# Two recurrent weight matrices of a GRU kept as two f16 parts instead of three bf16 parts, on one core

## The chip, the core and the metric

The kernel runs on one core of a Trainium2 chip. Times are device microseconds. A core has TensorE (matrix products, reading SBUF and writing PSUM), VectorE, ScalarE and GpSimd (element-wise work), and SyncE, whose queue issues most transfers here. Each engine works off its own list of instructions in order; engines wait for each other through semaphores. What is measured is the whole kernel, from input in device memory to output in device memory.

## What is computed

Shapes: x is 64 x 64 x 256 (batch, time, features), the condition 64 x 256. The first layer is an attention over two keys, one learned and one from the condition; its result is added to x. The second layer is a GRU over the 64 time steps with a conditioning term, and its result is added again.

```python
x = x + attention(x, cond)            # two keys per head, so its softmax is a sigmoid
vz = cond @ C_z + b_z                 # vr, vh alike
xz = x @ W_z                          # xr, xh alike, for all time steps
def step(h, xs):
    z = sigmoid(xzt + h @ U_z + vz)
    r = sigmoid(xrt + h @ U_r + vr)
    hh = tanh(xht + r * h @ U + vh)   # (r * h) @ U
    return (1 - z) * h + z * hh
x = x + scan(step)                    # h starts at zero
```

U_z, U_r and U are 256 x 256 in f32. The kernel calls the gates Z, R and C (C is the candidate hh).

## The kernel before

**Layout.** Features lie on the 128 partitions in two blocks (m for outputs, k for inputs, KC = 2), the batch of 64 along the free dimension. One step of one gate is therefore a 128 x 128 weight against 64 columns, for each pair (m, k).

**Precision.** A product in f32 is put together from cheaper ones. The projections x @ W of four time steps (a group, GS = 4) are made at once: W and x each in a high and a low part, three passes for each (m, k), 12 passes of 256 columns for a gate and group (project, L383). The recurrent products use f16 parts of h (h16) and of r*h (rh16), two each, against parts of U (u_part): three bf16 parts for R and C, two f16 parts for Z. recur(g, par, v, n, ...) (L389) multiplies part n of the moving side with the first `len(u_part[g]) - n` parts of U. So R and C have 3 passes with the high half of h and 2 with the low half for each (m, k), 20 matmuls a step each; Z has 2 and 1, 12 a step. All gates are summed up in PSUM at a scale: R and C at H_SCALE = 2^10, Z at a scale that the kernel finds from the largest absolute value in U_z, so that its parts fit f16. ScalarE takes the scale out again when it applies sigmoid or tanh: as a constant for R (L554) and C (L570), through `unscale[:, 0:1]`, one f32 a partition, for Z (L559).

**A time step.** TensorE (group, L408) does R with the first half of h (k = 0), Z likewise, R with the second half, then R with the two low halves (this releases r_pre[0] and then r_pre[1]), and the rest of Z. While ScalarE and VectorE make r and r*h, it transposes the result of the step before (L427) and does some passes of C's projection for the following group (WHILE_RH). Then come C's products with rh16 in the same order: high half k = 0, high half k = 1, low halves (c_pre). While tanh and the new h are made, it does 6 to 8 more passes of projections (WHILE_H). In the last group there is no following group and no such filling.

VectorE cuts h and r*h in in_parts (L697): for k = 0 the high half as soon as its input is there (L705), then the whole in f32 (L704), then the high half for k = 1 (L705), then the two low halves as whole minus high half (L709). Each of the four pieces releases its semaphore, and TensorE's weight loads wait for them one by one.

In the first two steps of a group ScalarE and VectorE also split x for the group after the next (L507, L659), and in some steps ScalarE writes the gates' constant terms into PSUM (seed, L526) and copies finished output (copy_pair, L540).

**Before the loop.** The attention runs over four slices of 16 time steps. For each, TensorE makes the scores (L345), ScalarE the sigmoid (L503), VectorE masks it (mask, L635) and TensorE multiplies (L361). VectorE's list goes, in program order: maximum of |U_z| (L619), small copies, its copies of slice 0, then the scale's chain (L671 to L679: u_pow, unscale, scale, u_scale), three scalings of vcond (L682), then the first mask. GpSimd takes the maximum over the partitions (partition_all_reduce, L761), then makes the parts of W and U, gate after gate, R, C, Z (from L763 on); TensorE waits for all of them (w_split) ahead of its first projection. SyncE's queue issues the loads in the order of the program (L235 to L248): small inputs, conditioning weights, W_q and W_proj, U_z, slice 0 of x, then W_r, U_r, W, U, slice 1 of x, W_z, and the rest of x.

Of the kernel before, what the change touches and what calls it, by code (L numbers as in the profile page):

```python
# [39 lines left out]
P = 128  # L40
# [16 lines left out]
def build(nc, x, condT_vectors, consts, W_qT, W_kv, W_proj, W_z, U_z, C_z, W_r, U_r, C_r, W, U, C_, out):  # L57
# [8 lines left out]
    with ExitStack() as ctx:  # L66
# [3 lines left out]
        def sem(name):  # L70
            return ctx.enter_context(nc.semaphore(name))
# [19 lines left out]
        u_part = {g: [sb(f"u{g}_{n}", [P, KC, D], F16 if g == Z else BF16) for n in range(2 if g == Z else 3)]  # L91
                  for g in (Z, R, C)}
# [28 lines left out]
        u_max = sb("u_max", [P, 1])  # L121
        u_top = sb("u_top", [P, 1])
        u_pow = sb("u_pow", [P, 1])
        u_scale = sb("u_scale", [P, 1])
        scale = sb("scale", [P, 1])
        unscale = sb("unscale", [P, 1])
# [10 lines left out]
        uz_in = sem("uz_in")  # L137
# [86 lines left out]
        @block.sync  # L224
        def _(sp):
            def weights(src, dst, arrived):
                sp.dma_start(dst[:], src.rearrange("(k p) n -> p k n", p=P)).then_inc(arrived, 16)

            def load_x(s):
                for q in range(2):  # L230
                    src = x[:, s * TS:(s + 1) * TS, :].rearrange("b (i q) d -> q b i d", q=2)[q]
                    sp.dma_start(xn[q * B:(q + 1) * B, s % 2], src).then_inc(x_in[s], 16)


            sp.dma_start(small[:], condT_vectors).then_inc(small_in, 16)  # L235
            sp.dma_start(cst[:], consts).then_inc(small_in, 16)
            for g, w in ((R, C_r), (Z, C_z), (C, C_)):
                weights(w, w_cond[g], cond_w_in)
            weights(W_qT, wqT, attn_in)
            weights(W_proj, wp, attn_in)  # L240
            weights(U_z, w_rec[Z], uz_in)
            load_x(0)
            for g, w, u in ((R, W_r, U_r), (C, W, U)):
                weights(w, w_in[g], gate_in[g])
                weights(u, w_rec[g], gate_in[g])
            load_x(1)
            weights(W_z, w_in[Z], gate_in[Z])
            for s in range(2, SLICES):  # L248
                sp.wait_ge(turn_ready, 4 * (s - 1))
                load_x(s)  # L250
            with sp.Fori(0, T // 2) as pair:
                sp.wait_ge(o_ready, pair + 1)
                dst = out.rearrange("b (i q) d -> q b i d", q=2)[:, :, bass.ds(pair, 1)]
                sp.dma_start(dst.rearrange("q b i d -> q b (i d)"),
                             turned_back[:, bass.ds(pair, 1), :].rearrange("p i d -> p (i d)")
                             ).then_inc(out_done, 16)
            sp.wait_ge(out_done, 16 * T // 2)
# [218 lines left out]
        def _(act):  # L476
# [55 lines left out]

            act.wait_ge(v_ready, 2)
# [11 lines left out]
            def group(grp, par, first=False, last=False):  # L545
                for v in range(GS):
# [4 lines left out]
                    if not (first and v == 0):  # L551
                        for m in range(KC):
                            act.wait_ge(r_pre[m], one_more)
                            nc.scalar.activation(r_g[:, m], gate(R, m, par, v), ACT.Sigmoid,  # L554
                                                 scale=1 / H_SCALE).then_inc(r_ready[m], 1)
                    if v == 0 and not (first or last):
# [3 lines left out]
                                         scale=unscale[:, 0:1]).then_inc(z_ready, 1)  # L560
# [7 lines left out]
                    for m in range(KC):  # L568
                        act.wait_ge(c_pre[m], one_more)
                        nc.scalar.activation(c_g[:, m], gate(C, m, par, v), ACT.Tanh,  # L570
                                             scale=1 / H_SCALE).then_inc(c_ready[m], 1)
# [13 lines left out]
        def _(dve):  # L585
# [17 lines left out]
            for n, rows in enumerate((slice(0, 2), slice(2, 4))):  # L603
# [4 lines left out]
                for o in (2 * n, 2 * n + 1):  # L608
# [9 lines left out]
            dve.wait_ge(uz_in, 16)  # L618
            nc.vector.tensor_reduce(u_max[:], w_rec[Z][:].rearrange("p k n -> p (k n)"), mybir.AxisListType.X,  # L619
                                    ALU.max, apply_absolute_value=True).then_inc(u_max_ready, 1)  # L620
# [48 lines left out]

# [11 lines left out]
            for g in range(3):  # L681
                i = nc.vector.tensor_scalar(vcond[:, g], vcond[:, g],  # L682
                                            scale[:, 0:1] if g == Z else H_SCALE, None, ALU.mult)
# [66 lines left out]
        def _(pool):  # L750
# [3 lines left out]
            def after(i):  # L754
# [5 lines left out]
            pool.wait_ge(u_max_ready, 1)  # L760
            nc.gpsimd.partition_all_reduce(u_top[:], u_max[:], P, bass.bass_isa.ReduceOp.max  # L761
                                           ).then_inc(u_top_ready, 1)
            for g in (R, C, Z):  # L763
                pool.wait_ge(gate_in[g], 16 if g == Z else 16 * 2)
                if g == Z:
                    pool.wait_ge(scale_ready, 4)
                    nc.gpsimd.tensor_scalar(w_rec[g][:], w_rec[g][:], u_scale[:, 0:1], None, ALU.mult)
                after(nc.gpsimd.tensor_scalar(w_in[g][:], w_in[g][:], scale[:, 0:1] if g == Z else H_SCALE,
                                              None, ALU.mult))
                after(copy(w_hi[g][:], w_in[g][:]))  # L770
                tt(w_lo[g][:], w_in[g][:], w_hi[g][:].bitcast(F32), ALU.subtract).then_inc(w_split, 1)
                for part in u_part[g][:-1]:
                    after(copy(part[:], w_rec[g][:]))
                    if part is u_part[Z][0]:
                        tt(u_part[g][-1][:], w_rec[g][:], part[:], ALU.subtract).then_inc(w_split, 1)
                    else:
                        after(tt(w_rec[g][:], w_rec[g][:], part[:], ALU.subtract))
                if g != Z:
                    copy(u_part[g][-1][:], w_rec[g][:]).then_inc(w_split, 1)
# [39 lines left out]
```

## Time and profile before

| | us |
|---|---|
| median of 3 runs | 277.58 |
| lowest and highest run | 272.81, 279.74 |
| span of the profiled execution (first to last instruction) | 268.9 |
| TensorE busy | 252.9 (94%) |
| VectorE busy | 193.2 (72%) |
| ScalarE busy | 131.5 (49%) |
| GpSimd busy | 23.1 (9%) |

The profiled execution has no time of its own beside its span; the runs shown lie 3.9 to 10.8 us above the span. Busy time of TensorE is that of matmul records, which overlap: a matmul of 64 columns is recorded with 193 ns and the next one starts much earlier. In the profile PE is TensorE, PEld its weight loads, DVE is VectorE, ACT is ScalarE, POOL is GpSimd, SPq the transfers that SyncE issues. L370 is the line of all matmuls that add to a gate; their tiles tell them apart (h or rh on the moving side for recurrent products, x_hi and x_lo for projections).

### The profile page before, as it was taken

How to read it: one execution, taken by the hardware profiler on the slowest of the kernel's cores; microseconds unless marked ns; L12 is line 12 of the kernel's file. 1: busy time of each engine (PE TensorE's matmuls, PEld its weight loads, DVE VectorE, ACT ScalarE, POOL GpSimd, SP SyncE). 2: the span in 40 equal slices, each digit the busy share in tenths (PEclk: the TensorE clock that was granted, in tenths of full speed). 3: DMA queues.
4: the chain of work that ended last, by engine and by line, in shares of the span. 5: the costliest groups of instructions: out<-in, count | busy, mean ns of one | idle time of the engine just before them, and what ended most of it. 6: DMA issues, size and time to landing. Idle time of an engine off the chain costs nothing.

```text
span 268.9 us, 11140 instructions
## 1 busy us (share of the span) xinstructions
PE 252.9 (94%) x4358; PEld 233.3 (87%) x4358; DVE 193.2 (72%) x977; ACT 131.5 (49%) x487; POOL 23.1 (9%) x27
## 2 busy tenths in 40 slices
PE   8899999999999999999999999999999999999760
PEld 4899999999898989898999999898989898989640
DVE  2438746755787888878787878787887878787760
ACT  1048244463646463746464555646463746464330
POOL 0019994000000000000000000000000000000000
PEclk9999999999999999999999999999999999999995
DMA  7999650000000100000000000000000000000001
GB/s 215 256 251 203 141 93 2 0 4 0 2 28 22 30 18 27 18 24 19 19 19 19 19 19 21 19 25 18 25 18 27 18 24 19 19 19 19 22 24 38
DMA packets 12223, 12.16 MB, mean 45 GB/s; under 512 B 432, under 2 KB 12208, under 8 KB 12208
## 3 DMA queue, kind: packets, MB, share of 16 engines
q1 hardware_dynamic: 11664, 11.42, 17.8%
q10 hardware_dynamic: 544, 0.52, 0.6%
q8 instruction: 11, 0.18, 0.3%
q14 instruction: 4, 0.03, 0.1%
HBM read 7.75 MB, written 4.19 MB: 44 GB/s over the span
## 4 chain that ended last, share of the span: by engine, by line
PE 85%; DVE 5%; ACT 3%; issue 2%; DMA 2%; SPq 1%; DVEq 0%; ACTq 0%
PE ps L370 68%; PE ps L361 5%; PE ps L345 3%; PE ps L427 2%; PE ps L320 2%; DMA w_cond<-in_L_cond_C 2%; DVE rh L705 2%; ACT r_g L554 2%; PE ps L290 1%; PE ps L281 1%; PE ps L303 1%; ACT nproj L488 1%; DVE xT L652 1%; PE ps L298 1%; DVE w1m L638 1%
## 5 line engine op out<-in xcount | busy, mean ns | idle before, releaser
L370 PE MATMUL ps<-h,u 128*128 128x64 f16 x2016 | 71.2, 193 | 2.2 <-DVE h L705 2.2
L370 PEld LDWEIGHTS ps<-h,u 128*128 128x128 bf16 x2016 | 63.8, 98 | 6.4 <-DVE h L705 2.5
L370 PE MATMUL ps<-rh,u 128*128 128x64 f16 x1260 | 58.8, 194 | 2.8 <-DVE rh L705 2.6
L370 PEld LDWEIGHTS ps<-rh,u 128*128 128x128 bf16 x1260 | 46.2, 98 | 13.6 <-issue 5.0
L370 PE MATMUL ps<-x_hi,w_lo 128*128 128x256 f32 x192 | 52.3, 294 | 0.0
L370 PE MATMUL ps<-x_hi,w_hi 128*128 128x256 f32 x192 | 51.6, 301 | 0.0
L554 ACT ACTIVATE r_g<-ps 128x64 f32<-128x64 f32 x126 | 21.5, 222 | 59.0 <-PE ps L370 57.3
L705 DVE TENSOR_TENSOR rh<-r_g,hs 128x64 f16<-128x64 f32 x126 | 28.0, 222 | 23.1 <-ACT r_g L554 22.3
L370 PE MATMUL ps<-x_lo,w_hi 128*128 128x256 f32 x192 | 40.6, 294 | 0.0
L570 ACT ACTIVATE c_g<-ps 128x64 f32<-128x64 f32 x128 | 21.9, 223 | 34.0 <-PE ps L370 34.0
L726 DVE SCALAR_TENSOR_TENSOR zc<-z_g,c_g 128x64 f32<-128x64 f32 x128 | 23.1, 222 | 19.5 <-ACT c_g L570 19.5
L370 PEld LDWEIGHTS ps<-x_hi,w_lo 128*128 128x128 f32 x192 | 36.9, 192 | 0.0
L370 PEld LDWEIGHTS ps<-x_hi,w_hi 128*128 128x128 f32 x192 | 35.7, 192 | 0.2 <-ACT ps L528 0.2
L528 ACT COPY ps<-vcond 128x512 f32<-128x512 f32 x50 | 29.4, 591 | 2.0 <-DVE xT L652 1.4
L370 PEld LDWEIGHTS ps<-x_lo,w_hi 128*128 128x128 f32 x192 | 30.0, 192 | 0.0
L705 DVE TENSOR_TENSOR h<-zc,keep 128x64 f16<-128x64 f32 x126 | 27.5, 218 | 0.0
L559 ACT ACTIVATE z_g<-ps,unscale 128x128 f32<-128x128 f32 x64 | 23.6, 369 | 1.6 <-PE ps L370 1.1
L709 DVE TENSOR_TENSOR rh<-rh,rh 128x64 f16<-128x64 f32 x126 | 22.3, 218 | 0.0
L709 DVE TENSOR_TENSOR h<-hs,h 128x64 f16<-128x64 f32 x126 | 22.2, 218 | 0.0
L427 PE MATMUL ps<-cst,y 128*128 128x128 f32 x62 | 19.0, 307 | 0.0
L722 DVE SCALAR_TENSOR_TENSOR keep<-z_g,hs 128x128 f32<-128x128 f32 x64 | 18.2, 284 | 1.1 <-ACT z_g L559 1.1
L739 DVE SCALAR_TENSOR_TENSOR y<-hs,xT 128x128 f32<-128x128 f32 x64 | 18.2, 285 | 0.0
(69 smaller groups left out, 271.6 us busy)
## 6 DMA issues: line engine op xcount, KB each, us to landing
xn<-in_x SPq DMA_DIRECT2D x8, 512.0 KB, 9.0
out<-turned_back SPq DMA_DIRECT2D x32, 128.0 KB
wkv<-in_L_cond_W_kv ACTq DMA_DIRECT2D x2, 256.0 KB, 3.8
w_cond<-in_L_cond_C_r SPq DMA_DIRECT2D x1, 256.0 KB, 4.3
w_cond<-in_L_cond_C_z SPq DMA_DIRECT2D x1, 256.0 KB, 4.6
w_cond<-in_L_cond_C SPq DMA_DIRECT2D x1, 256.0 KB, 5.1
wqT<-in_W_qT SPq DMA_DIRECT2D x1, 256.0 KB, 5.4
wp<-in_L_cond_W_proj SPq DMA_DIRECT2D x1, 256.0 KB, 5.7
```

Source lines behind the costliest of these rows:

```text
L361: i = mm(bank[:, :, gl * GB:(gl + 1) * GB], nproj[:, gh * 4 + gl, m * P:(m + 1) * P], w1m[:, gh * 4 + gl], start=(gl == 0), stop=True, ski ...
L370: return mm(dst, lhsT, rhs, start=False, stop=False, skip_group_check=True)
L427: i = nc.tensor.transpose(ps[:, YT_BANK, (v % 2) * P:(v % 2 + 1) * P], y[:, (v // 2 + 1) % 2, v % 2].rearrange("p t b -> p (t b)"), ident)
L528: nc.scalar.copy(gate_both(g, par, 0, GS).rearrange("p k (t b) -> p k t b", t=GS), vcond[:, g].rearrange("p k (u b) -> p k u b", u=1).broa ...
L554: nc.scalar.activation(r_g[:, m], gate(R, m, par, v), ACT.Sigmoid, scale=1 / H_SCALE).then_inc(r_ready[m], 1)
L559: nc.scalar.activation(z_g[:], gate_both(Z, par, v), ACT.Sigmoid, scale=unscale[:, 0:1]).then_inc(z_ready, 1)
L570: nc.scalar.activation(c_g[:, m], gate(C, m, par, v), ACT.Tanh, scale=1 / H_SCALE).then_inc(c_ready[m], 1)
L705: nc.vector.tensor_tensor(parts[0][:, k], a[:, k], b[:, k], op).then_inc(parts_ready[0][k], 1)
L709: nc.vector.tensor_tensor(parts[1][:, k], whole[:, k], parts[0][:, k], ALU.subtract).then_inc(parts_ready[1][k], 1)
L722: nc.vector.scalar_tensor_tensor(out=keep[:], in0=z_g[:], scalar=1.0, in1=prev, op0=ALU.subtract, op1=ALU.mult)
L726: nc.vector.scalar_tensor_tensor(out=zc[:, k], in0=z_g[:, k], scalar=H_SCALE, in1=c_g[:, k], op0=ALU.mult, op1=ALU.mult).then_inc(zc_ready ...
L739: nc.vector.scalar_tensor_tensor(out=y[:, slot, :, v % 2], in0=now, scalar=1 / H_SCALE, in1=xT[:, :, bass.ds(t, 1), :].rearrange("p k t b ...
```

## The change

U_r and U are split as U_z was: scaled by a power of two so that the largest value fits, then cut into two f16 parts. The scale's tiles get three columns, one for each gate. The maxima of the three matrices are taken one after another on VectorE, behind its copies of slice 0, and one all-reduce of GpSimd takes all three columns. GpSimd waits for the scales ahead of its work on the first gate. The loads of the three U's now stand together, behind slice 0 of x, and the W's behind them. ScalarE loads the three values of `unscale` into registers once, ahead of its first seed, and its sigmoids and tanh take their scale from these registers. recur is unchanged: with two parts for R and C it makes 2 + 1 passes for each (m, k), 12 matmuls a step in place of 20.

```diff
-        u_part = {g: [sb(f"u{g}_{n}", [P, KC, D], F16 if g == Z else BF16) for n in range(2 if g == Z else 3)]
-                  for g in (Z, R, C)}
+        u_part = {g: [sb(f"u{g}_{n}", [P, KC, D], F16) for n in range(2)] for g in (Z, R, C)}
...
-            weights(U_z, w_rec[Z], uz_in)
             load_x(0)
-            for g, w, u in ((R, W_r, U_r), (C, W, U)):
+            for g, u in ((Z, U_z), (R, U_r), (C, U)):
+                weights(u, w_rec[g], u_in[g])
+            for g, w in ((R, W_r), (C, W)):
                 weights(w, w_in[g], gate_in[g])
-                weights(u, w_rec[g], gate_in[g])
             load_x(1)
...
+            act.wait_ge(scale_ready, 2)
+            unscale_of = []
+            for g in range(3):
+                reg = act.alloc_register(f"unscale{g}")
+                act.reg_load(reg, unscale[0:1, g:g + 1].bitcast(I32))
+                unscale_of.append(reg)
+
             act.wait_ge(v_ready, 2)
...
-                                                 scale=1 / H_SCALE).then_inc(r_ready[m], 1)
+                                                 scale=unscale_of[R]).then_inc(r_ready[m], 1)
...
-                                         scale=unscale[:, 0:1]).then_inc(z_ready, 1)
+                                         scale=unscale_of[Z]).then_inc(z_ready, 1)
...
-                                             scale=1 / H_SCALE).then_inc(c_ready[m], 1)
+                                             scale=unscale_of[C]).then_inc(c_ready[m], 1)
...
-            dve.wait_ge(uz_in, 16)
-            nc.vector.tensor_reduce(u_max[:], w_rec[Z][:].rearrange("p k n -> p (k n)"), mybir.AxisListType.X,
-                                    ALU.max, apply_absolute_value=True).then_inc(u_max_ready, 1)
             dve.wait_ge(pe_prep, 4)
...
-
+            for g in (Z, R, C):
+                dve.wait_ge(u_in[g], 16)
+                nc.vector.tensor_reduce(u_max[:, g:g + 1], w_rec[g][:].rearrange("p k n -> p (k n)"),
+                                        mybir.AxisListType.X, ALU.max,
+                                        apply_absolute_value=True).then_inc(u_max_ready, 1)
             dve.wait_ge(u_top_ready, 1)
...
             for g in range(3):
                 i = nc.vector.tensor_scalar(vcond[:, g], vcond[:, g],
-                                            scale[:, 0:1] if g == Z else H_SCALE, None, ALU.mult)
+                                            scale[:, g:g + 1], None, ALU.mult)
...
-            pool.wait_ge(u_max_ready, 1)
+            pool.wait_ge(u_max_ready, 3)
             nc.gpsimd.partition_all_reduce(u_top[:], u_max[:], P, bass.bass_isa.ReduceOp.max
                                            ).then_inc(u_top_ready, 1)
+            pool.wait_ge(scale_ready, 4)
             for g in (R, C, Z):
-                pool.wait_ge(gate_in[g], 16 if g == Z else 16 * 2)
-                if g == Z:
-                    pool.wait_ge(scale_ready, 4)
-                    nc.gpsimd.tensor_scalar(w_rec[g][:], w_rec[g][:], u_scale[:, 0:1], None, ALU.mult)
-                after(nc.gpsimd.tensor_scalar(w_in[g][:], w_in[g][:], scale[:, 0:1] if g == Z else H_SCALE,
-                                              None, ALU.mult))
+                pool.wait_ge(gate_in[g], 16)
+                nc.gpsimd.tensor_scalar(w_rec[g][:], w_rec[g][:], u_scale[:, g:g + 1], None, ALU.mult)
+                after(nc.gpsimd.tensor_scalar(w_in[g][:], w_in[g][:], scale[:, g:g + 1], None, ALU.mult))
...
-                for part in u_part[g][:-1]:
-                    after(copy(part[:], w_rec[g][:]))
-                    if part is u_part[Z][0]:
-                        tt(u_part[g][-1][:], w_rec[g][:], part[:], ALU.subtract).then_inc(w_split, 1)
-                    else:
-                        after(tt(w_rec[g][:], w_rec[g][:], part[:], ALU.subtract))
-                if g != Z:
-                    copy(u_part[g][-1][:], w_rec[g][:]).then_inc(w_split, 1)
+                after(copy(u_part[g][0][:], w_rec[g][:]))
+                tt(u_part[g][1][:], w_rec[g][:], u_part[g][0][:], ALU.subtract).then_inc(w_split, 1)
```

## Rows read from the trace of the kernel before

**Rows 1.** Stage table: stretch, its length, busy time (instructions) per engine, clock, DMA

```profile
core 0: us, PE busy (x) PEld busy (x) DVE busy (x) ACT busy (x) POOL busy (x), PEclk, DMA share, GB/s
110.76:249.35 138.59, 136.69 (x2734) 126.68 (x2731) 111.29 (x638) 75.55 (x296) 0.00 (x0) 1.00 0.07 21
249.35:258.65 9.30, 6.77 (x165) 5.63 (x162) 7.02 (x42) 3.42 (x16) 0.00 (x0) 1.00 0.10 29
```

**Rows 2.** Chain that ended last, in order of time: start, length, what

```profile
57.36 2.87 PE ps L370 x24
...
251.58 0.85 PE ps L370 x20
...
252.99 0.85 PE ps L370 x16
...
255.55 0.23 ACT r_g L554
...
258.65 0.23 ACT r_g L554
```

**Rows 3.** Timeline, VectorE in one late step: start, length, instruction, count, idle before

```profile
251.30 0.22 DVE L705 TENSOR_TENSOR h<-zc,keep 128x64 f16<-128x64 f32 x1
...
251.78 0.35 DVE L709 TENSOR_TENSOR h<-hs,h 128x64 f16<-128x64 f32 x2
...
253.19 0.35 DVE L709 TENSOR_TENSOR rh<-rh,rh 128x64 f16<-128x64 f32 x2
```

**Rows 4.** Timeline, TensorE: an unbroken R and Z block; two matmuls after a wait

```profile
119.46 0.93 PE L370 MATMUL ps<-h,u 128*128 128x64 f16 x26
...
251.58 0.23 PE L370 MATMUL ps<-h,u 128*128 128x64 f16 x2 [0.73 <-DVE h L705]
```

**Rows 5.** Groups by line and shape: count, busy us, mean ns, idle before

```profile
L370 PE MATMUL ps<-h,u 128*128 128x64 f16 x2016 | 71.2, 193 | 2.2 <-DVE h L705 2.2
...
L528 ACT COPY ps<-vcond 128x512 f32<-128x512 f32 x50 | 29.4, 591 | 2.0 <-DVE xT L652 1.4
...
L559 ACT ACTIVATE z_g<-ps,unscale 128x128 f32<-128x128 f32 x64 | 23.6, 369 | 1.6 <-PE ps L370 1.1
...
L554 ACT ACTIVATE r_g<-ps 128x64 f32<-128x64 f32 x126 | 21.5, 222 | 59.0 <-PE ps L370 57.3
...
L542 ACT COPY turned_back<-ps 128x256 f32 x28 | 10.3, 369 | 0.0
...
L542 ACT COPY turned_back<-ps 128x256 f32<-128x256 f32 x4 | 1.5, 368 | 1.3 <-PE ps L470 1.3
```

**Rows 6.** Timeline, VectorE before the loop

```profile
11.15 0.68 DVE L619 TENSOR_REDUCE u_max<-w_rec 128x1 f32<-128x512 f32 x1
...
22.28 0.14 DVE L671 TENSOR_SCALAR u_pow<-u_top 128x1 int32<-128x1 int32 x1
...
22.91 0.68 DVE L682 TENSOR_SCALAR vcond<-vcond,scale 128x128 f32<-128x128 f32 x1
...
25.88 1.34 DVE L638 TENSOR_TENSOR w1m<-w,cst 128x512 f32<-128x512 f32 x1 [1.04 <-ACT w L503]
...
51.39 1.42 DVE L659 TENSOR_TENSOR x_lo<-xT,x_hi 128x256 fp32r<-128x256 f32 x4
```

**Rows 7.** Timeline, GpSimd before the loop

```profile
11.96 0.38 POOL L761 PARTITION_ALL_REDUCE u_top<-u_max  x1 [11.53 <-DVE u_max L619]
19.39 1.53 POOL L768 TENSOR_SCALAR w_in<-w_in 128x512 f32<-128x512 f32 x1 [7.04 <-issue]
...
36.14 1.55 POOL L767 TENSOR_SCALAR w_rec<-w_rec,u_scale 128x512 f32<-128x512 f32 x1
...
42.01 1.16 POOL L775 TENSOR_TENSOR u<-w_rec,u 128x512 f16<-128x512 f32 x1
```

**Rows 8.** Timeline, ScalarE ahead of the loop

```profile
54.62 0.59 ACT L528 COPY ps<-vcond 128x512 f32<-128x512 f32 x1
...
63.55 0.34 ACT L554 ACTIVATE r_g<-ps 128x64 f32<-128x64 f32 x2 [2.57 <-PE ps L370]
```

More of the change, by code:

```diff
@@ L120, in build @@
         rh16 = [sb(f"rh16_{n}", [P, KC, B], F16) for n in range(2)]
[L121 to L126, printed above, removed]
+        u_max = sb("u_max", [P, 3])
+        u_top = sb("u_top", [P, 3])
+        u_pow = sb("u_pow", [P, 3])
+        u_scale = sb("u_scale", [P, 3])
+        scale = sb("scale", [P, 3])
+        unscale = sb("unscale", [P, 3])
         keep = sb("keep", [P, KC, B])
@@ L136, in build @@
         gate_in = [sem("gate_in_z"), sem("gate_in_r"), sem("gate_in_c")]
-        uz_in = sem("uz_in")
+        u_in = [sem("u_in_z"), sem("u_in_r"), sem("u_in_c")]
         cond_w_in = sem("cond_w_in")
```

## The prediction

> **What bounds the kernel now.** I read the stage table first. Nearly all of the span is the loop over 64 time steps, in which TensorE's records fill the time at granted clock 1.00, the 2.4 GHz level [rows 1]. That looks like a TensorE bound, yet the last four steps, which have no projections for a following group to fill in, show 6.77 us of TensorE in 9.30 [rows 1] and are hardly shorter. So I went to the chain of waits for these four. The reset gates of two steps start at 255.55 and 258.65: a step takes 3.10 with TensorE idle a quarter of it [rows 2]. Over the whole loop the first reset gate starts at 63.55 and the last at 258.65, 62 steps, 195.10 us, 3.147 each [rows 2, 8]. Two limits lie close together: a chain of 3.10 through all engines, and about 0.05 that full TensorE work adds to it.
>
> What makes the 3.10 is in VectorE's list for one step. The state h leaves VectorE in four pieces: two high halves (L705) and, after the whole h, two low halves (L709). The first piece starts at 251.30, the last ends at 251.78 + 0.35 = 252.13 [rows 3]. TensorE starts the R block at 251.58; its first 20 matmuls, at whose end r's first half may run, take 0.85 [rows 2]. Unbroken they would take less: 26 matmuls in 0.93, of which 0.19 is the last one's own length, give a pitch of 0.030 [rows 4, 5], and the first pitch after a wait is 0.23 - 0.19 = 0.04 [rows 4]. So 0.04 + 18 x 0.030 + 0.19 = 0.77; 0.08 of the 0.85 is waiting for VectorE. Read backwards: low half there at 252.13, release 0.05, then two matmuls, 0.04 apart, the second 0.19 long: 252.41, against 251.58 + 0.85 = 252.43. The C block is built alike: last low half of r*h at 253.19 + 0.35 = 253.54, two matmuls, 253.82, against 252.99 + 0.85 = 253.84 [rows 2, 3]. **The reader is to see** that VectorE's cutting of h and of r*h, and not the count of matmuls, sets when sigmoid and tanh may start; only the matmuls behind the last piece count.
>
> **The loop, part by part.** R and C go from 3 + 2 passes per (m, k) to 2 + 1, so each from 20 to 12 matmuls a step: 16 fewer, 0.48 us of TensorE at 0.030. By TensorE alone that would be 62 x 0.48 = 29.8 us. I don't count that, since the chain stays. What stays of it: behind the last piece of h there is one matmul instead of two before r's first half, 0.04; behind the last piece of r*h the same, 0.04. New chain 3.10 - 0.08 = 3.02.
>
> Does the fill still make TensorE late? Today it comes so late that a step takes 3.147 on average; of its lateness 0.08 is swallowed by the wait for the low half, so it is about 0.08 + 0.05 = 0.13. After the change two matmuls fewer follow c's first half, so it is about 0.07 late. It may be later than that: the new R block has 14 matmuls up to r's first half, 0.04 + 12 x 0.030 = 0.40, and the low half comes 0.60 after h's first piece (252.18 - 251.58); 0.20 of lateness is free. So the loop goes to 62 x 3.02 = 187.2, a gain of 7.9. Ahead of the first reset gate TensorE works off the first group's projections without a gap, so there six matmuls fewer count in full, 0.18; in the last step the C block alone gives 0.04. Together 8.1. That weights are f16 now costs nothing: the 26 matmuls of pitch 0.030 mix R's bf16 and Z's f16 parts [rows 4].
>
> **The scale from a register.** Two activations a step lie on the chain (first halves of r and c). No row shows an activation with a register operand. From below: z_g takes its scale through a pointer now, 369 ns for 128 columns, r_g has a constant, 222 for 64 [rows 5]. Copies on the same engine cost (591 - 369) / 256 = 0.87 ns a column, so 64 columns are 56 ns and the pointer is 369 - 222 - 56 = 91. If a register counts as a constant, r and c stay at 222 and z, which is off the chain, gets 91 shorter: no change in the sum. From above: it costs what the pointer costs, 91 each, 62 x 0.182 = 11.3 us. I take the lower end: the 28 copies of turned_back inside the loop have their address from a register and take 369 ns, the 4 outside have it as a constant and take 368 [rows 5]. The Trainium skill, "ScalarE: Activation LUTs", section "What ACT_TABLE_LOAD costs", gives about 93 ns for each pointer operand, which agrees with the 91 here; it gives no price for a register, and by its pointer price the sum would turn into a loss.
>
> **The prologue.** Three maxima in place of one move from 11.15, where VectorE was idle, to behind its last copy of slice 0, where the scale's chain began at 22.28 [rows 6]. Behind them on VectorE wait u_pow and three more small operations, three scalings of vcond and the first mask, for which TensorE waits. The inputs are there: GpSimd has used W_r at 19.39 [rows 7], and the U's now stand on SyncE's queue where W_r, U_r and W stood. 22.28 + 3 x 0.68 = 24.32; 0.13 to GpSimd and 0.38 of all-reduce [rows 7]: 24.83; the four small operations took 22.28 to 22.91 [rows 6], so 25.46. The vcond scalings overlapped GpSimd work before; now GpSimd is idle there. I take 0.2 to 0.3 each, 26.2 against the mask's start at 25.88 [rows 6]: 0.3 late. Ends: 0, if the maxima overlap a little and the mask, which took 1.34 beside GpSimd [rows 6], runs alone; above, three scalings at 0.68 as u_max plus an all-reduce three times as long, some 2.4.
>
> GpSimd itself: after the all-reduce it did nothing for 7.04 us that the profile explains, from 12.34 to 19.39 [rows 7]. I read that as loading its code, and it moves along: restart at 24.8 + 7.0 = 31.8. All three gates now take Z's path, which ran from 36.14 to 42.01 + 1.16 = 43.17, 7.03 [rows 7]; three are 21.1, done at 52.9. TensorE needs the parts at 57.36 [rows 2]: hidden, with 4.4 to spare. The Trainium skill, "GPSIMD Engine Reference", section 2.1, speaks against the move: the first call after a reload pays about 6 us that no instruction shows. By it GpSimd would be done at 51.8, and the sum would be the same. What isn't free: GpSimd's last subtraction (1.16) now runs at about 51.7, beside VectorE's x_lo at 51.39, which is followed by the mask that TensorE waits for [rows 6, 7]. Between 0 and 1.16; I take half, 0.6.
>
> Register loads: three on ScalarE, between its last softmax and the seed at 54.62 of 0.59; TensorE's start at 57.36 leaves 2.1 [rows 2, 8]. No row shows such a load. Ends: nothing, and the one stall of this trace that a fetch by a sequencer may explain, GpSimd's 7.04 [rows 7], 4.9 beyond the cover. I take nothing: three words are little, and that stall stands behind a change of code. The Trainium skill, "Runtime: NRT & Kernel Launch", section "Instruction fetch mechanics", has about 200 ns a register, which would be hidden too. The reordered loads only bring x's first slice forward and cost nothing.
>
> **Sum.** -8.1 + 0.3 + 0.6 = -7.2. The profiled execution's span is 268.9, so 261.7 after; the page gives no time of its own beside the span. The runs shown lie 3.9 to 10.8 above that span, and I move their median: 277.58 - 7.2 = **270.4**.
>
> **Rivals.** (1) *A register scale costs like a pointer.* Place: r and c on the chain. Price +11.3: 281.7, slower than before; it decides from 7.2 / 124 = 58 ns per activation. For: it is the only row of a scale that isn't a constant. Against: loop copies with register addresses cost nothing extra. (2) *It costs something smaller,* 10 to 45 ns: 271.6 to 276.0. (3) *The chain stays at 3.10*, because another engine closes it: the first two steps of each group also carry x_lo on VectorE and x_hi on ScalarE. Then only 62 x 0.047 = 2.9 and 0.2 are gained, and 277.58 - 3.1 + 0.9 = 275.4. For: VectorE's list is dense; against: the gaps of a plain step [rows 3]. (4) *GpSimd comes last in the prologue.* It decides from a restart later than 36.2; a reload twice as long (14.1) would end at 60.0, +2.6: 273.0. (5) *The granted clock falls* to the 1.2 GHz level as TensorE idles more. Against: the last four steps kept 1.00 with TensorE busy 6.77 of 9.30 [rows 1]. With the pitch doubled the loop alone would lose tens of us.
>
> **How the numbers follow.** My forecast 0.62; (1) 0.08; (2) 0.10; (3) 0.10; (4) 0.08; (5) 0.02. Its own range: 269.5 with a free prologue, 273.1 with both its costs at the top; medians of so few runs that lie 272.81 to 279.74 widen this to 266 downward. The range must reach into (2) to (4): 266 to 277. Two per cent, about what a measurement of this kernel tells from no change, is 5.6 us: faster means below 272.0. That is nearly all of my forecast (0.56) and a little of (2): 0.58. Slower by over 2% is above 283.1: the upper part of (1) and (5): 0.06. The rest, 0.36, is within.
>
> **What would show it.** Right: reset gates 3.02 apart in the loop and in the last four steps alike; TensorE's busy share in the loop down from 99% (136.69 of 138.59 [rows 1]) to some 87% (3.10 - 0.48 of 3.02), at clock 1.00; r_g and c_g still 222 ns, z_g about 91 shorter; GpSimd starting at about 31.8 and done before TensorE's first projection. Wrong: r_g near 310 ns or a longer gap from TensorE's last matmul to r_g (1, 2); the loop at 3.10 with VectorE or ScalarE named ahead of the gates (3); TensorE waiting for GpSimd at 57 (4).

## The result, and the profile after

The median of 21 runs is 275.37 us after the change and 276.82 before (21 runs in the same comparison). In many executions of either kernel the granted clock stands at its lower level for some 15 us early on, which lengthens them by several us; without those the ratio is 0.9846, with a 95% interval of 0.9814 to 0.9879, or about 4.2 us of 271. So the kernel became 1.5% faster, less than the 7.2 us of the forecast. The profile shown here as "after" is that of `again`, the changed kernel run once more: 266.81 us, a span of 264.9, against 268.9 before.

| part | before | after | difference | forecast |
|---|---|---|---|---|
| start to the first reset gate | 63.55 | 65.78 | +2.23 | +0.72 |
| 62 steps, first to last reset gate | 195.10 | 188.93 | -6.17 | -7.9 |
| behind the last reset gate | 10.2 | 10.2 | 0.0 | -0.04 |
| span | 268.9 | 264.9 | -4.0 | -7.2 |

The gain is where it was looked for, but smaller: of the 3.2 us that are missing, 1.7 are missing in the loop and 1.5 ahead of it.

The loop first. The stage table of the changed kernel (columns as in [rows 1]), over the steps with a following group, the two steps that lead into the last group (the first of them still has fill work), and the last two steps:

```profile
112.00:249.00 137.00, 131.91 (x2064) 114.42 (x2065) 112.88 (x654) 70.09 (x302) 0.00 (x0) 1.00 0.07 22
242.25:248.33 6.08, 5.02 (x88) 4.03 (x85) 4.67 (x28) 3.19 (x14) 0.00 (x0) 1.00 0.06 17
248.33:254.71 6.38, 4.76 (x78) 4.03 (x75) 4.67 (x28) 2.13 (x12) 0.00 (x0) 0.54 0.11 32
```

ScalarE's timeline of the same kernel, the reset gates of these steps (start, length of both halves, idle before):

```profile
242.25 0.34 ACT L560 ACTIVATE r_g<-ps 128x64 f32<-128x64 f32 x2 [1.32 <-PE ps L369]
245.29 0.34 ACT L560 ACTIVATE r_g<-ps 128x64 f32<-128x64 f32 x2 [0.39 <-PE ps L369]
248.33 0.34 ACT L560 ACTIVATE r_g<-ps 128x64 f32<-128x64 f32 x2 [1.32 <-PE ps L369]
251.52 0.34 ACT L560 ACTIVATE r_g<-ps 128x64 f32<-128x64 f32 x2 [1.17 <-PE ps L369]
254.71 0.34 ACT L560 ACTIVATE r_g<-ps 128x64 f32<-128x64 f32 x2 [1.44 <-PE ps L369]
```

A step takes 3.04, with fill work and without it. The 0.05 that full TensorE work added before is gone: one limit is left, the chain. Only the last two steps take 3.19, and there the clock row falls to 0.54: before, the same stretch kept 1.00 [rows 1]. Here is what TensorE did: in the changed kernel the step just ahead of the fall, and in the kernel before its last two steps:

```profile
245.29:248.33 3.04, 2.02 (x43) 1.52 (x40) 2.34 (x14) 0.91 (x6) 0.00 (x0) 1.00 0.09 24
```

```profile
252.45:258.65 6.20, 4.58 (x112) 3.75 (x109) 4.68 (x28) 2.37 (x11) 0.00 (x0) 1.00 0.09 28
```

It was busy for 2.02 of 3.04 us ahead of the fall, and for 4.58 of 6.20 where the clock stayed.

The groups by form (count, busy us, mean ns, idle before), answering [rows 5], and two blocks of TensorE's timeline in one step, answering [rows 4]:

```profile
L369 PE MATMUL ps<-rh,u 128*128 128x64 f16 x756 | 51.4, 198 | 5.7 <-DVE rh L712 3.5
...
L560 ACT ACTIVATE r_g<-ps 128x64 f32<-128x64 f32 x126 | 21.3, 221 | 55.2 <-PE ps L369 53.9
...
L576 ACT ACTIVATE c_g<-ps 128x64 f32<-128x64 f32 x128 | 21.8, 221 | 40.4 <-PE ps L369 40.4
...
L565 ACT ACTIVATE z_g<-ps 128x128 f32<-128x128 f32 x64 | 17.9, 280 | 1.7 <-PE ps L369 1.7
```

```profile
201.94 1.02 PE L369 MATMUL ps<-h,u 128*128 128x64 f16 x24
...
203.25 0.87 PE L369 MATMUL ps<-rh,u 128*128 128x64 f16 x12
```

A scale from a register costs what a constant costs: r_g takes 221 where it took 222, and z_g, which had a pointer, went from 369 to 280. And the block of r*h, now 12 matmuls, would take 0.04 + 10 x 0.030 + 0.19 = 0.53 unbroken; it takes 0.87. The rest is waiting for VectorE's pieces.

Now the stretch ahead of the loop. VectorE, answering [rows 6] (start, length, instruction, count, idle before):

```profile
22.87 1.86 DVE L674 TENSOR_REDUCE u_max<-w_rec 128x1 f32<-128x512 f32 x3
25.29 0.17 DVE L678 TENSOR_SCALAR u_pow<-u_top 128x3 int32<-128x3 int32 x1 [0.56 <-POOL u_top L768]
...
26.57 0.68 DVE L641 TENSOR_TENSOR w1m<-w,cst 128x512 f32<-128x512 f32 x1
...
36.27 1.42 DVE L641 TENSOR_TENSOR w1m<-w,cst 128x512 f32<-128x512 f32 x1 [1.30 <-ACT w L502]
...
52.97 2.40 DVE L662 TENSOR_TENSOR x_lo<-xT,x_hi 128x256 fp32r<-128x256 f32 x4
55.29 0.68 DVE L641 TENSOR_TENSOR w1m<-w,cst 128x512 f32<-128x512 f32 x1
```

GpSimd, answering [rows 7]:

```profile
24.87 0.39 POOL L768 PARTITION_ALL_REDUCE u_top<-u_max  x1 [24.44 <-DVE u_max L674]
31.99 1.57 POOL L773 TENSOR_SCALAR w_rec<-w_rec,u_scale 128x512 f32<-128x512 f32 x1 [6.73 <-issue]
...
51.01 1.27 POOL L776 TENSOR_TENSOR w_lo<-w_in,w_hi 128x512 fp32r<-128x512 f32 x1
...
52.92 1.16 POOL L778 TENSOR_TENSOR u<-w_rec,u 128x512 f16<-128x512 f32 x1
```

TensorE, the start of its first slice of x and the two places where it waited:

```profile
17.70 1.04 PE L319 MATMUL ps<-cst,xn 128*128 128x128 f32 x8
...
27.74 1.09 PE L319 MATMUL ps<-cst,xn 128*128 128x128 f32 x8 [0.82 <-DMA xn<-in_x]
...
56.02 3.84 PE L360 MATMUL ps<-w1m,nproj 128*128 128x128 f32 x32 [1.10 <-DVE w1m L641]
```

The same in the kernel before:

```profile
17.10 1.04 PE L320 MATMUL ps<-cst,xn 128*128 128x128 f32 x8
...
26.15 1.04 PE L320 MATMUL ps<-cst,xn 128*128 128x128 f32 x8
...
53.52 3.84 PE L361 MATMUL ps<-w1m,nproj 128*128 128x128 f32 x32 [0.17 <-DVE w1m L638]
```

Before, the last 32 matmuls began at 53.52 after a wait of 0.17; now at 56.02. These 2.50 come together as follows: TensorE began the first slice of x 0.6 later; at the second slice it was 1.6 late (its wait of 0.8 there, and the 0.2 by which the records overlapped at this place before, make up the rest); from there to the last scores nothing more is lost; and x_lo takes 2.40 instead of 1.42, beside GpSimd's subtractions at 51.01 and 52.92, which is 0.9 of the wait in front of the last mask. Behind that, the way to the first reset gate is 0.27 shorter, 0.17 of it through the smaller block ahead of that gate: +2.23. The three maxima, which I had charged with 0.3, cost TensorE nothing: the first mask is written from 26.57 on, and TensorE, which transposes the second slice of x ahead of the products that read this mask, gets that slice only at 27.7.

This split is that of one execution, and not the usual one. In the seven other profiles of kernels that take the maxima at this place (`after`, `after_warm`, `more_ahead`, `more_behind`, `pointer`, `uz_first`, `tail`) x_lo takes 3.53 to 3.92 and TensorE waits 2.23 to 2.62 in front of the last mask; `again` is milder because the late slice brought x_lo to a time when GpSimd's list was nearly done: 1.1 us of it were left at x_lo's start, 2.9 in `after_warm`.

### The profile page after: what moved, and what is told of

Read it like the earlier page. It is cut to its first block, busy times and chain, and to the rows that moved or that the text cites. A ratio compares the mean times of both kernels' runs of the same rounds, so it can differ in the third digit from the quotient of the medians.

```text
span 273.8 us, 9125 instructions
## 1 busy us (share of the span) xinstructions
PE 252.0 (92%) x3350; PEld 221.8 (81%) x3350; DVE 195.4 (71%) x979; ACT 122.4 (45%) x487; POOL 22.7 (8%) x23
## 4 chain that ended last, share of the span: by engine, by line
PE 67%; DVE 20%; ACT 4%; issue 3%; DMA 2%; SPq 1%; DVEq 0%
PE ps L369 48%; PE ps L360 6%; DVE rh L712 5%; DVE x_lo L662 4%; PE ps L344 3%; ACT r_g L560 3%; DVE rh L711 3%; DMA w_cond<-in_L_cond_C 2%; PE ps L289 2%; PE ps L319 2%; PE ps L280 2%; DVE zc L733 2%; PE ps L302 1%; PE ps L426 1%; PE ps L297 1%
## 5 line engine op out<-in xcount | busy, mean ns | idle before, releaser
L369 PE MATMUL ps<-h,u 128*128 128x64 f16 x1512 | 66.1, 196 | 2.3 <-DVE h L712 2.3
L369 PEld LDWEIGHTS ps<-h,u 128*128 128x128 f16 x1512 | 55.4, 99 | 9.3 <-DVE h L712 2.9
L369 PE MATMUL ps<-rh,u 128*128 128x64 f16 x756 | 51.4, 198 | 5.7 <-DVE rh L712 3.5
L369 PEld LDWEIGHTS ps<-rh,u 128*128 128x128 f16 x756 | 35.0, 98 | 22.6 <-DVE rh L712 8.0
L360 PE MATMUL ps<-w1m,nproj 128*128 128x128 f32 x128 | 17.2, 293 | 2.4 <-DVE w1m L641 2.4
L565 ACT ACTIVATE z_g<-ps 128x128 f32<-128x128 f32 x64 | 17.9, 280 | 1.7 <-PE ps L369 1.7
```

The costliest lines, as they stand in the source:

```text
L360: i = mm(bank[:, :, gl * GB:(gl + 1) * GB], nproj[:, gh * 4 + gl, m * P:(m + 1) * P], w1m[:, gh * 4 + gl], start=(gl == 0), stop=True, ski ...
L369: return mm(dst, lhsT, rhs, start=False, stop=False, skip_group_check=True)
L565: nc.scalar.activation(z_g[:], gate_both(Z, par, v), ACT.Sigmoid, scale=unscale_of[Z]).then_inc(z_ready, 1)
```

## The experiments

### The changed kernel once more

`again` has no edit; it gives the profile above.

> The changed kernel, unaltered, for a profile to set the others against. Its first profile shows reset gates 3.04 us apart over 60 steps, 3.19 in the last two at the 1.2 GHz level, and VectorE's x_lo ahead of the loop at 3.53 us instead of 1.42. Theory: the missing 3 us of my 7.2 lie ahead of the first reset gate (some 2 us, x_lo beside GpSimd) and in the step (3.04, not 3.02). Then the first reset gate starts at about 66, 2.4 later than the 63.55 of before, and the kernel is 4 us faster than before. Rival: the step is fine and the loss lies elsewhere in the prologue (maxima, register loads on ScalarE); then x_lo is short and another row is long.

Measured: a median of 275.79 us in four runs (266.81 to 278.15), 266.81 in the execution with the profile; steps 3.04, r_g 221, x_lo 2.40 for four where 1.42 was the row before [rows 6]. What follows stands above.

### Matmuls ahead of, and behind, VectorE's last piece

Eight matmuls a step with zero weights, which add nothing to the gates, once in the passes of the high halves and once in those of the low halves:

```diff
+if n == 0 and g != Z:        # more_behind: n == 1
+    add(gate(g, m, par, v), zeros[:, 0:P], parts[n][:, k])
```

> The changed kernel with 4 more matmuls a step in R and 4 in C, each with zero weights (they add nothing), all in the passes with the high half, so ahead of the last piece that VectorE sends. Theory (only matmuls behind the last piece count): reset gates stay 3.04 apart, time as the changed kernel within 1 us, 4 us faster than before. Rival (TensorE's count of matmuls sets the step): 8 x 0.03 = 0.24 a step, some 15 us slower than the changed kernel.

> The changed kernel with the same 8 zero matmuls a step, now in the passes with the low half, one ahead of each of its matmuls, so that two instead of one lie behind the last piece. Theory: each block costs 0.03 again, reset gates 3.10 apart, 62 x 0.06 = 3.7 us slower than the changed kernel and about as fast as before. Rival (count of matmuls): the same as with the 8 matmuls ahead, some 15 us slower. Rival (neither matters, the step is set by VectorE and ScalarE alone): 3.04.

Measured, reset gates of two neighbouring steps on ScalarE's timeline: `more_ahead`,

```profile
226.58 0.34 ACT L562 ACTIVATE r_g<-ps 128x64 f32<-128x64 f32 x2 [1.05 <-PE ps L369]
229.63 0.34 ACT L562 ACTIVATE r_g<-ps 128x64 f32<-128x64 f32 x2 [1.32 <-PE ps L369]
```

and `more_behind`,

```profile
228.75 0.34 ACT L562 ACTIVATE r_g<-ps 128x64 f32<-128x64 f32 x2 [0.86 <-PE ps L369]
231.84 0.34 ACT L562 ACTIVATE r_g<-ps 128x64 f32<-128x64 f32 x2 [1.02 <-PE ps L369]
```

Over all steps 3.04 and 3.10. The same eight matmuls cost nothing in one place and 0.057 a step in the other; the second kernel is back at 3.10, the chain of the kernel before. This settles the loop: half of the matmuls that the change removed (those in the high halves) were worth nothing to the chain, and what the chain gained comes from those behind the last piece. In `more_ahead` the clock also stayed at 1.00 to the end and its last two steps took 3.04 too, which pointed to `tail` below. The times, medians of 277.98 us (266.40 to 280.18) and 279.88 (277.32 to 284.25) of four runs each, spread too widely to show 3.5 us, so the steps are compared and not the times.

### The scale by a pointer

```diff
-scale=unscale_of[R]
+scale=unscale[:, R:R + 1]      # and so for Z and C; the register loads go
```

> The changed kernel with all three gates' scales read through a pointer to a column of unscale, no registers and no register loads. Theory (a register costs like a constant, a pointer 91 ns): r_g and c_g at 310 ns instead of 221, z_g at 369 instead of 280, reset gates 3.04 + 0.18 = 3.22 apart, 11 us slower than the changed kernel, some 7 slower than before. Rival (a register has a hidden cost on the chain that a pointer has not): less than 11 us slower.

Measured: 298.16 us (296.93 to 301.37), against 275.79 of the changed kernel and 279.96 of the kernel before beside it. Groups by form, and two reset gates on ScalarE's timeline:

```profile
L570 ACT ACTIVATE c_g<-ps,unscale 128x64 f32<-128x64 f32 x128 | 33.2, 311 | 36.8 <-PE ps L369 36.8
L554 ACT ACTIVATE r_g<-ps,unscale 128x64 f32<-128x64 f32 x126 | 32.7, 310 | 54.1 <-PE ps L369 53.1
```

```profile
200.42 0.52 ACT L554 ACTIVATE r_g<-ps,unscale 128x64 f32<-128x64 f32 x2 [1.03 <-PE ps L369]
...
203.79 0.52 ACT L554 ACTIVATE r_g<-ps,unscale 128x64 f32<-128x64 f32 x2 [1.30 <-PE ps L369]
```

The price on one activation is 310 - 221 = 89 ns, as taken from [rows 5]. The Trainium skill, "ScalarE: Activation LUTs", section "What ACT_TABLE_LOAD costs", gives about 93 for it; the trace agrees. The price on the chain is larger than I expected: 3.36 to 3.37 a step, 0.32 more, not 2 x 0.09. The pair of halves takes 0.52 instead of 0.34, so the second half ends 0.18 later, twice the price, and what needs both halves (the whole r*h, and then its low halves) comes later by that. Two such pairs a step are 0.36 at most; 0.32 was measured. Which instruction behind them takes up the difference was not tried.

### Where U_z is loaded

The change moved U_z's load behind the first slice of x. Put back ahead of it:

```diff
+weights(U_z, w_rec[Z], u_in[Z])
 load_x(0)
-for g, u in ((Z, U_z), (R, U_r), (C, U)):
+for g, u in ((R, U_r), (C, U)):
```

> The changed kernel with one load moved back: U_z ahead of slice 0 of x, as before. Every trace of the changed kernel so far shows x's slice 1 landing at 26.6 to 28.4 us (25.3 before) and TensorE waiting 0.8 us for it. Theory (the order of the loads does it: slice 0, now a place earlier, takes bandwidth from what stands ahead of it, and the queue gets to slice 1 later): slice 1 lands near 25.3 again, the wait of 0.8 is gone, first reset gate about 0.8 earlier, time 0.8 less than the changed kernel. Rival (transfers only differ from run to run): no change.

Measured: 267.98 us, ratio 0.9853 to the kernel before (0.9819 to 0.9888), the same as the changed kernel. The second slice did land earlier, at 25.15, and TensorE no longer waited for it (among the earlier profiles of the changed kernel that wait is in `again` alone, not in every one). But the first reset gate came at 66.90, later than in `again`. VectorE, GpSimd and TensorE at that place:

```profile
51.33 3.54 DVE L663 TENSOR_TENSOR x_lo<-xT,x_hi 128x256 fp32r<-128x256 f32 x4
```

```profile
50.93 1.27 POOL L777 TENSOR_TENSOR w_lo<-w_in,w_hi 128x512 fp32r<-128x512 f32 x1
...
53.04 1.21 POOL L779 TENSOR_TENSOR u<-w_rec,u 128x512 f16<-128x512 f32 x1
```

```profile
55.52 5.46 PE L361 MATMUL ps<-w1m,nproj 128*128 128x128 f32 x32 [2.24 <-DVE w1m L642]
```

With VectorE 1.6 us earlier, x_lo starts while GpSimd still has two subtractions to finish (from 50.93 and from 53.04) and takes 3.54. TensorE waits 2.24 instead of the 0.17 of the kernel before, and its next 32 matmuls take 5.46 instead of 3.84. So the gain of the earlier slice is taken back at the next meeting. That the load order delays the slice isn't settled: with the changed order it landed between 24.9 and 28.4, and in the old order at 25.3 in the kernel before and at 27.4 in `before_warm`.

### Maxima early, so that GpSimd is done early

The three U's ahead of the first slice on SyncE's queue, and the maxima in VectorE's idle spell in front of its copy of s_off:

```diff
-load_x(0)
 for g, u in ((Z, U_z), (R, U_r), (C, U)):
     weights(u, w_rec[g], u_in[g])
+load_x(0)
...
+# the loop over u_max, moved here from behind the last copy of slice 0
 dve.wait_ge(pe_prep, 4)
```

> The changed kernel with the three U loads ahead of slice 0 of x and the three maxima back where VectorE was idle, ahead of its first copies of scores' constants. GpSimd can then do its all-reduce at about 15 and reload its code until about 22, done with all parts at about 43 instead of 54. Theory (the collision of VectorE's x_lo and masks with GpSimd's subtractions costs 1.3 to 1.5 us): x_lo back at 1.42 us for its four, the first reset gate some 1.5 us earlier, minus up to 1 us because slice 0 of x lands later; net 0.5 to 1.5 us faster than the changed kernel. Rival (x_lo is long for another reason): x_lo stays at 2.4 and nothing is gained.

Measured: a median of 270.35 us in four runs (265.63 to 276.51). The execution with the profile took 265.63, its span is 263.8, and the first reset gate comes at 64.49, 1.3 earlier than in `again`. GpSimd, VectorE and TensorE:

```profile
24.16 1.64 POOL L773 TENSOR_SCALAR w_rec<-w_rec,u_scale 128x512 f32<-128x512 f32 x1 [9.64 <-DVE u_scale L686]
...
45.32 1.49 POOL L778 TENSOR_TENSOR u<-w_rec,u 128x512 f16<-128x512 f32 x1
```

```profile
52.59 1.42 DVE L667 TENSOR_TENSOR x_lo<-xT,x_hi 128x256 fp32r<-128x256 f32 x4
```

```profile
54.72 3.84 PE L360 MATMUL ps<-w1m,nproj 128*128 128x128 f32 x32 [0.17 <-DVE w1m L646]
```

GpSimd is done at 46.8; x_lo is back at 1.42 and the wait at 0.17. x_lo starts at nearly the same time as in `again`, so this shows that the lengthened x_lo is GpSimd's doing. The price: the first slice lands at 17.99 instead of 16.4, behind the three U's, and sets TensorE's start.

### TensorE kept busy in the last group

```diff
+def idle(n):
+    for _ in range(n):
+        mm(ps[:, 1, 0:256], zeros[:, 0:P], zeros[:, 0:256], start=True, stop=True)
...
+if last:
+    idle(2)                  # ahead of the C block
...
+if last and v < GS - 1:
+    idle(5)                  # behind it
```

These matmuls of zeros are read by nobody.

> The changed kernel with matmuls of zeros into an unused PSUM bank in the last group, 2 in each wait for r*h and 5 in each wait for h, so that TensorE is as busy as in the loop. The changed kernel's last two steps took 3.19 at the 1.2 GHz level. Theory (the clock fell because TensorE idles more in the last group than before): clock stays 1.00 to the end of the steps, last steps 3.04, 0.3 us plus some 0.3 in the last transposes gained. Rival (the fall has another cause): still 3.19.

Measured, the last two reset gates:

```profile
258.56 0.34 ACT L568 ACTIVATE r_g<-ps 128x64 f32<-128x64 f32 x2 [1.05 <-PE ps L369]
261.61 0.34 ACT L568 ACTIVATE r_g<-ps 128x64 f32<-128x64 f32 x2 [1.32 <-PE ps L369]
```

3.05 apart instead of 3.19, at a granted clock of 1.00: the clock and not the chain made the last two steps long. The time, 267.50 us (266.94 to 273.97), ratio 0.9837 to the kernel before (0.9813 to 0.9861), doesn't resolve a gain of 0.3.

### A kernel before and a kernel after without the early fall of the clock

Both kernels got eight matmuls of zeros where TensorE waits early for the condition's weights:

```diff
+for _ in range(8):
+    mm(ps[:, 7, :], zeros[:, 0:P], zeros[:], start=True, stop=True)
 pe.wait_ge(cond_w_in, 16 * 3)
```

> The kernel before with 8 matmuls of zeros while TensorE waits for the conditioning weights, nothing else. It is there to set the next kernel against: many executions of both kernels show the clock at the 1.2 GHz level between 9 and 24 us, which blurs the comparison. Theory: the clock stays 1.00 there in every execution, time 271 to 272 with little spread. Rival (the fall has another cause): spread as wide as now.

> The changed kernel with the same 8 matmuls. Theory: against the kernel before with them the change is worth 6.2 in the loop minus about 2 to 3 ahead of it, so 3.5 to 4.2 us, 1.3 to 1.5 per cent, as between undisturbed executions of the two kernels. Rival (the change is worth 7 us and only the clock hid it): 7.

Measured: 272.21 us before (271.30 to 273.82) and 269.34 after (267.01 to 270.49), medians of 12 runs each, so 2.9 us; the means lie 3.6 apart (2.7 to 4.5 with 95%). The 7.2 of the forecast are excluded: even the fastest run after is only 6.8 below the slowest before. By their mean granted clock (0.987 to 0.992 before, 0.963 to 0.974 after) none of these 24 runs has the early fall. The runs after lie in two groups: five around 267.4 (mean granted clock 0.971 or 0.972) and seven around 269.5 (0.963 or 0.964, one 0.974). The profiled one is of the second, and its first reset gate comes at 68.14, 3.34 later than in `before_warm`; VectorE, then the stage table:

```profile
52.57 3.53 DVE L664 TENSOR_TENSOR x_lo<-xT,x_hi 128x256 fp32r<-128x256 f32 x4
```

```profile
53.00:56.70 3.70, 1.52 (x14) 1.33 (x12) 3.70 (x6) 2.64 (x9) 2.40 (x3) 1.00 0.00 0
56.76:62.20 5.44, 5.44 (x34) 5.44 (x35) 2.79 (x4) 0.95 (x2) 0.00 (x0) 0.69 0.00 2
```

x_lo beside GpSimd keeps TensorE idle for 2.18 of the 3.70 us from 53.00 to 56.70; directly behind, its granted clock is 0.69 over 5.44 us, and 32 matmuls that take 3.84 at 1.00 take 5.46. So the collision of x_lo with GpSimd costs 2.24 - 0.17 = 2.1 of waiting, and here 1.6 of clock on top. The second part doesn't follow in every run. It is there in six of the seven profiles with this wait, but not in `tail`, the same two stretches:

```profile
59.17:62.87 3.70, 1.52 (x14) 1.33 (x12) 3.70 (x6) 2.65 (x9) 2.41 (x3) 1.00 0.00 0
62.93:66.77 3.84, 3.84 (x34) 3.84 (x35) 2.80 (x4) 0.96 (x2) 0.00 (x0) 1.00 0.01 2
```

TensorE was as idle, and the clock stayed at 1.00. Whether the two groups of `after_warm` differ by this wasn't seen, since only one of its runs has a profile.

### All of it together

`early_tail_warm` is `early`, `tail` and the eight matmuls. `best` has in addition the four small operations of the scale directly behind the early maxima, so that GpSimd need not wait until 24.16:

```diff
 # behind the maxima, ahead of the copy of s_off
+dve.wait_ge(u_top_ready, 1)
+...  u_pow, unscale, scale, u_scale, moved up from behind slice 0
```

> Both edits together (maxima and U loads early, matmuls of zeros in the last group), and 8 more matmuls of zeros while TensorE waits for the conditioning weights, where some executions show the 1.2 GHz level from 9 to 24 us. Theory: 1 to 2 us faster than the changed kernel in an undisturbed execution, and the clock at 1.00 between 9 and 24 us. Rival: the extra matmuls only delay the conditioning products, or the clock falls nevertheless.

> The changed kernel with U loads and maxima early, the scale's chain right behind the maxima (VectorE idles there), matmuls of zeros in the last group and the 8 in the early wait. GpSimd should start at about 22, not 24.2, and be done at about 43. Theory: x_lo at 1.42, first reset gate at about 64, 1.5 to 2.5 us faster than the changed kernel, 5.5 to 6.5 faster than before. Rival (slice 0 of x, which now lands a little later, eats it up): as fast as the changed kernel.

Measured: `early_tail_warm` 266.71 us (265.14 to 268.57), ratio 0.9841 (0.9791 to 0.9891); `best` 267.21 (265.03 to 270.17), ratio 0.9831 (0.9782 to 0.9881), both to the kernel before. `best` ran on the same chip beside the two kernels above: 5.0 less than `before_warm`, where 5.5 to 6.5 was expected, and 2.1 less than `after_warm`, which is about the price of the collision. One of its six runs, 270.17, has a mean granted clock of 0.976 against 0.989 to 0.992 of the others, and no profile says where it fell. Both kernels have x_lo at 1.42 and steps of 3.05 to the end. The earlier scale of `best` brought nothing: GpSimd started at 24.33, after 7.32 us that no instruction explains, where 22 was expected, and in that run the U's and the first slice landed late (15.8 and 20.7, against 13.3 and 18.0 in `early`). By their times the two kernels can't be told apart.

## Why the prediction was right and wrong

**Inside the range, by luck.** The median of 275.37 lies between 266 and 277, 5.0 above the forecast of 270.4. The upper part of that range stands there for rivals 2 to 4, and none of them came. So that the median lies inside is luck: the sum had a gain of 7.2, and 4.2 is what the ratio shows. A change of over two per cent had 0.58; what came, 1.5%, lies in the part that had 0.36.

**Right: only what stands behind VectorE's last piece counts.** 29.8 us of TensorE work went and 6.2 came of it. `more_ahead` and `more_behind` show it by themselves. Rival 3, another engine closing the chain at 3.10, is out: 3.04 in every step but the last two.

**Mis-sized: the new chain, 3.02.** Measured 3.043 in 60 of 62 steps. The term was one pitch of 0.04 less for each block. But the one matmul that is left now itself follows a wait, and the trace records such a matmul at 203 ns where one in a row has 193; the mean of the r*h block rose to 198, from this row of the kernel before:

```profile
L370 PE MATMUL ps<-rh,u 128*128 128x64 f16 x1260 | 58.8, 194 | 2.8 <-DVE rh L705 2.6
```

So by the records a block gained 0.04 - 0.01 = 0.03, and `more_behind`, which put one matmul back in each block, lost the same, 0.057 for two. Over 60 steps the difference to 3.02 is 1.4 of the 1.7 that the loop fell short; the last two steps, 0.17 each, are the rest.

**Partly true: rival 5, the clock.** I gave it 0.02 on the ground that the last steps had kept 1.00 with TensorE busy 6.77 of 9.30 [rows 1]. With less work for it (2.02 of 3.04 in the step ahead) the clock fell to 0.54 in the last two. The price was 0.3 us, not tens, since the chain hardly hangs on TensorE's pitch there. In the middle of the kernel, behind the collision, the same fall costs 1.6 where it comes.

**Right: the register.** Its lower end, nothing, was the right one, so rivals 1 and 2 are out; z_g's forecast of 91 less was 89. The register loads show no price; no row shows one of them by itself, so the 200 ns that the forecast named beside them isn't tested here. What was wrong is rival 1's own: 11.3 us counted the two first halves alone; the pair's second half comes later by twice the price, and 62 x 0.32 = 20 us would have been right.

**Wrong: the prologue, +0.72 against +2.23.** The maxima (0.3) cost nothing. GpSimd's schedule was good: restart 31.99 against 31.8, done 54.1 against 52.9, in time for the projections; rival 4 is out. The all-reduce over three columns took 0.39, against 0.38 over one. The Trainium skill, "GPSIMD Engine Reference", section 2.1, has a reload of about 6 us; the trace has 6.73 here. The step that failed is the term for x_lo: "between 0 and 1.16; I take half" looked at GpSimd's last subtraction alone and took a VectorE instruction beside it to lose no more than that one's length. Each of GpSimd's late operations can hold x_lo up: +0.98 in `again`, +2.1 in `uz_first` and `after_warm`, and then TensorE, kept waiting that long, went on at a lower clock in six of seven profiles, which the sum had no term for. In `after_warm`, where TensorE comes to the first two slices of x no later than in `before_warm`, that is the whole of the loss: 2.0 of wait and 1.6 of clock, less 0.3. In `again` x_lo's share is 0.9, and 1.6 were lost at the first two slices of x, for whose reordered loads the forecast had "cost nothing". The rows for x_lo were there: the mask at 25.88 took 1.34 beside GpSimd [rows 6], 0.68 elsewhere in that trace; I used them for the first mask and not for x_lo. The Trainium skill, "SBUF — State Buffer", section "Who interferes with whom", says that a VectorE instruction with two inputs in SBUF contends with a GpSimd instruction that reads SBUF; mask and x_lo are of that kind, and `early`, without GpSimd beside x_lo, agrees.

**Open.** 0.6 of the later start of the first slice and the second slice's landing (24.9 to 28.4 with one and the same order of loads) vary from run to run; what share of the +2.23 in `again` is the change's isn't settled. Nor is it shown why the clock fell behind the collision in six profiles and not in the seventh. Three measures of the gain lie side by side: 4.2 us by the ratio of the main comparison, 4.0 by the spans of `again` and the kernel before, 2.9 by the medians of `after_warm` and `before_warm`.

**The busy share.** I expected TensorE's share in the loop to fall to some 87%; it fell to 131.91 of 137.00, 96%. Each matmul's record is 0.19 to 0.20 long, so a wait up to that length behind a matmul stands as busy: the r*h block above has 0.34 of waiting in 0.87 "busy". The sum did not rest on it, but the sign to look for was wrong.

## What to carry to other kernels

When an operand arrives in pieces, count only the matmuls behind its last piece; a cut of work ahead of it is worth nothing while the chain stays, and a lone matmul left behind a wait costs a little more than one in a row. When a side engine's work is moved later, lay its whole list, not its last instruction, beside what the critical engine's list holds at that time, and allow for a lower clock of TensorE after the wait. A per-instruction price on a split activation falls on the second half twice.

## What the runs showed of the hardware that I had not expected

A register operand as an activation's scale has the duration of a constant (221 against 222 ns), where a pointer costs 89 more. VectorE's x_lo, 0.42 us for one alone, took up to 1.49 beside GpSimd's operations (`pointer`), and a mask up to 1.69 instead of 0.68 (`early`). After TensorE had been busy for 1.52 of 3.70 us its granted clock was 0.69 over the following 5.44 in `after_warm`, and 1.00 after the same 1.52 of 3.70 in `tail`. With eight matmuls of zeros in an early wait none of 24 runs of two kernels shows the early fall of the clock, where 14 of 25 runs of the unaltered kernel before beside them do, by their mean granted clock (0.950 to 0.972); the price was some 0.4% of the time (1.0038, 1.001 to 1.0067).
